# Picking one of eight maps by three bits of its number, with the biases added in PSUM

## The diff under test

The row's choice is now a number from 0 to 7, in three bits. The product with maps 4 to 7 comes first and ScalarE copies it to SBUF; the product with maps 0 to 3 follows in the same bank, and one predicated copy by bit 2 puts it over the other where the bit says so. Two more predicated copies, of two maps and of one, then narrow the four left to one by bits 1 and 0. The eight biases are laid out over all partitions, split into three bf16 parts on GpSimd before the last stage, and added in PSUM by a bf16 product ahead of each product with maps; the transpose of the choice, the product that picks the bias and the sums on GpSimd go. The orders and lags of all engines are new, the extra banks, the order of the last turns and its filler products go, and the constant `dead` (zeros) is now added with the residual.

```diff
-PE_SHARED = {("norm_T", 0): (0, 7), ("sc01", 1): (7, 8), ("norm_T", 1): (8, 10), ("T0", 2): (10, 11), ("queries", 3): (11, 12)}
-ACT_SHARED = {("norm2", 0): (0, 4), ("xTs", 0): (4, 5), ("qs", 0): (5, 6), ("xTs", 1): (6, 8)}
-DVE_SHARED = {("stats2", 0): (0, 4), ("stats2", 1): (4, 5), ("bias0", 2): (5, 7), ("bias2", 2): (7, 8), ("max1", 2): (8, 10), ("max0", 3): (10, 11), ("mix", 4): (11, 12)}
...
+    c[:, C_LOW:C_BIT] = T - 1 - np.arange(T)
+    c[:, C_BIT:C_END] = 2 ** np.arange(3)
...
-        b2 = sb("b2", [T, D])
+        b2 = sb("b2", [128, T * D])
+        b2s = sb("b2s", [128, T * D], BF16)
+        bit = sb("bit", [128, 3], U32)
...
-        (m["w2"][:, :, :], a["w2"]), (m["b2"][:, :], a["b2"]),
+        (m["w2"][:, :, :], a["w2"]), (m["b2"][:, :], a["b2"].rearrange("(o n) -> o n", o=1).to_broadcast([128, T * D])),
...
-    def pool_program(pool, scatter, first):
+    def pool_program(pool, scatter, first, n_late):
         for b in range(first, B):
             scatter(pool, b)
+
+        def then(n, ins):
+            ins.then_inc(s_b2, 1)
+            pool.wait_ge(s_b2, n)
+
+        b2s = m["b2s"]
+        pool.wait_ge(s_late, 16 * n_late)
+        pool.wait_ge(s_gate, 1)
+        pool.wait_ge(s_scat, 16 * B)
+        then(1, nc.gpsimd.tensor_tensor(b2[:, :], b2[:, :], tg[:, 3:4].to_broadcast([128, T * D]), ALU.mult))
+        then(2, nc.gpsimd.tensor_copy(b2s[:, :], b2[:, :]))
+        then(3, nc.gpsimd.tensor_tensor(b2[:, :], b2[:, :], b2s[:, :], ALU.subtract))
+        then(4, nc.gpsimd.tensor_copy(b2s[32:64, :], b2[32:64, :]))
+        then(5, nc.gpsimd.tensor_copy(b2s[64:128, :], b2[64:128, :]))
+        then(6, nc.gpsimd.tensor_tensor(b2[64:128, :], b2[64:128, :], b2s[64:128, :], ALU.subtract))
+        then(7, nc.gpsimd.tensor_copy(b2s[64:96, :], b2[64:96, :]))
+        then(8, nc.gpsimd.memset(b2s[96:128, :], 0.0))
...
-        nc.vector.tensor_scalar(b2[:, :], b2[:, :], tg[0:T, 3:4], None, ALU.mult)
...
         def norm3_T(b, u):
             pe.wait_ge(s["xn3"], b + 1)
-            if b == B - 1:
-                pe.wait_ge(s["pTs"], N * B)
-            elif b == B - 2:
-                pe.wait_ge(s["pk"], 2 * (b - 1) + 1)
-            else:
-                wait(pe, s["x3b"], b)
+            wait(pe, s["pk"], b)
             if b == 0:
                 pe.wait_ge(h["add"], EARLY + LATER)
-            nc.tensor.transpose(row_bank(b)[:, 0:128], xn3[u][:, :], ident).then_inc(s["zT"], 1)
+            nc.tensor.transpose(bR[:, 0:128], xn3[u][:, :], ident).then_inc(s["zT"], 1)
 
         def signature(b, u):
             pe.wait_ge(s["zTs"], b + 1)
-            nc.tensor.matmul(row_bank(b)[:, 0:T], xn3T[u][:, :], sgn[:, :], start=True, stop=True).then_inc(s["sg"], 1)
+            nc.tensor.matmul(bR[:, 0:T], xn3T[u][:, :], sgn[:, :], start=True, stop=True).then_inc(s["sg"], 1)
 
         def maps(k):
             def stage(b, u):
                 if k == 0:
-                    pe.wait_ge(s["hTs"], b + 1)
-                elif b == B - 1:
-                    pe.wait_ge(s["pTs"], N * B)
-                elif b == B - 2:
-                    pe.wait_ge(s["os"], B)
-                elif b == B - 3:
-                    pe.wait_ge(s["sb"], NHF * B)
+                    pe.wait_ge(s["zTs"], b + 1)
+                    pe.wait_ge(s["oh"], b + 1)
                 else:
-                    pe.wait_ge(s["pk"], 2 * b + 1)
-                nc.tensor.matmul(map_bank(b, k)[:, :], xn3T[u][:, :], w2[:, k * HT:(k + 1) * HT, :], start=True, stop=True).then_inc(s["f"], 1)
+                    pe.wait_ge(s["mc"], b + 1)
+                first = HT * (1 - k)
+                nc.tensor.matmul(bF[:, :], onesb[:, :], b2s[:, first * D:(first + HT) * D], start=True, stop=False)
+                nc.tensor.matmul(bF[:, :], xn3T[u][:, :], w2[:, first:first + HT, :], start=False, stop=True).then_inc(s["f"], 1)
             return stage
 
-        def choice_T(b, u):
-            pe.wait_ge(s["oh"], b + 1)
-            nc.tensor.transpose(row_bank(b)[0:T, 0:128], OH[u][:, :], ident).then_inc(s["hT"], 1)
-
-        def picked_bias(b, u):
-            if b == B - 1:
-                pe.wait_ge(s["qs"], B)
-            elif b == B - 2:
-                pe.wait_ge(s["x3b"], b)
-            elif b == B - 3:
-                pe.wait_ge(s["sb"], NHF * B)
-            else:
-                pe.wait_ge(s["pk"], 2 * b + 2)
-            nc.tensor.matmul(choice_bank(b)[:, 0:128], OHT[u][:, :], b2[:, :], start=True, stop=True).then_inc(s["fb"], 1)
-
-        def warm(n):
+        pipeline(pe, B, [
+            (shared(0), 0), (shared(8), 8), (shared(10), 9), (shared(11), 10), (shared(9), 8), (probs_T(0), 8),
+            (heads_T, 9), (shared(6), 7), (probs_T(1), 8), (maps(1), 11), (scores(0), 7), (mixed_T, 9),
+            (shared(4), 6), (probs_T(2), 8), (norm3_T, 10), (probs_T(3), 8), (norm_T, 6), (shared(1), 0),
+            (shared(7), 7), (shared(5), 6), (project, 9), (signature, 10), (scores(1), 7), (weigh(0), 8),
+            (weigh(1), 8), (weigh(2), 8), (weigh(3), 8), (shared(2), 1), (shared(3), 5), (maps(0), 10), (queries, 6)])
...
-            nc.scalar.activation(xn3T[u][:, :], row_bank(b)[:, 0:128], ACT.Copy).then_inc(s["zTs"], 1)
-
-        def choice_T(b, u):
-            act.wait_ge(s["hT"], b + 1)
-            wait(act, s["fb"], b - 1)
-            nc.scalar.activation(OHT[u][:, :], row_bank(b)[0:T, 0:128], ACT.Copy).then_inc(s["hTs"], 1)
+            nc.scalar.activation(xn3T[u][:, :], bR[:, 0:128], ACT.Copy).then_inc(s["zTs"], 1)
+
+        def first_maps(b, u):
+            act.wait_ge(s["f"], 2 * b + 1)
+            wait(act, s["res"], b - 1)
+            nc.scalar.activation(picked[u][:, :, :].rearrange("p t d -> p (t d)"), bF[:, :], ACT.Copy).then_inc(s["mc"], 1)
 
         pipeline(act, B, [
-            (shared("pe0"), 0), (probs_T(0), 2), (shared("norm2"), 0), (norm2, 0), (norm3_T, 4),
-            (probs_T(1), 2), (mixed_T, 3), (shared("xTs"), 0), (norm_T, 0), (probs_T(2), 2), (choice_T, 4),
-            (probs_T(3), 2), (exps(0), 1), (heads, 2), (shared("qs"), 0), (queries, 0), (norm3, 3)])
+            (shared(4), 3), (queries, 3), (shared(6), 4), (norm3, 6), (shared(7), 4), (probs_T(0), 4),
+            (probs_T(1), 4), (norm2, 2), (mixed_T, 5), (shared(1), 1), (norm3_T, 6), (shared(3), 2), (shared(2), 1),
+            (shared(5), 3), (norm_T, 2), (probs_T(2), 4), (probs_T(3), 4), (exps(0), 3), (heads, 4), (first_maps, 6),
+            (shared(0), 0)])
...
         def residual(b, u):
             dve.wait_ge(s["y"], b + 1)
             dve.wait_ge(s["x2b"], b + 1)
-            wait(dve, s["x3b"], b - 1)
+            wait(dve, s["res"], b - 1)
+            wait(dve, s["xn3"], b - 1)
+            nc.vector.scalar_tensor_tensor(out=x3[u][:, :], in0=bB[:, 0:128], scalar=dead[:, b:b + 1], in1=x2b[u][:, :],
+                                           op0=ALU.add, op1=ALU.add).then_inc(s["x3"], 1)
+
+        def stats3(b, u):
+            apart(dve, started)
+            dve.wait_ge(s["x3"], b + 1)
             wait(dve, s["nb3"], b - 1)
-            wait(dve, s["xn3"], b - 1)
-            nc.vector.tensor_tensor(x3[u][:, :], bB[:, 0:128], x2b[u][:, :], ALU.add).then_inc(s["x3"], 1)
-            dve.wait_ge(s["x3"], b + 1)
             then(dve, nc.vector.bn_stats(st3[u][:, :], x3[u][:, :]))
             apart(dve, started)
             nc.vector.bn_aggr(mv3[u][:, :], st3[u][:, :]).then_inc(s["mv3"], 1)
 
         def choose(b, u):
             dve.wait_ge(s["sg"], b + 1)
-            wait(dve, s["hT"], b - 1)
             t = am[u]
-            then(dve, nc.vector.tensor_reduce(t[:, 0, 0:1], row_bank(b)[:, 0:T], AX.X, ALU.max))
-            then(dve, nc.vector.scalar_tensor_tensor(out=t[:, 1, :], in0=row_bank(b)[:, 0:T], scalar=t[:, 0, 0:1], in1=rankrow,
+            then(dve, nc.vector.tensor_reduce(t[:, 0, 0:1], bR[:, 0:T], AX.X, ALU.max))
+            then(dve, nc.vector.scalar_tensor_tensor(out=t[:, 1, :], in0=bR[:, 0:T], scalar=t[:, 0, 0:1], in1=low,
                                                      op0=ALU.is_equal, op1=ALU.mult))
-            then(dve, nc.vector.tensor_reduce(t[:, 2, 0:1], t[:, 1, :], AX.X, ALU.max))
-            nc.vector.tensor_scalar(OH[u][:, :], t[:, 1, :], t[:, 2, 0:1], None, ALU.is_equal).then_inc(s["oh"], 1)
-
-        def pick(k):
-            def stage(b, u):
-                dve.wait_ge(s["f"], 2 * b + k + 1)
-                dve.wait_ge(s["oh"], b + 1)
-                maps = map_bank(b, k)[:, :].rearrange("p (t d) -> p t d", t=HT)
-                own = OH[u][:, k * HT:(k + 1) * HT]
-                spread = lambda t: t.rearrange("p (t o) -> p t o", o=1).to_broadcast([128, HT, D])
-                if k == 0:
-                    wait(dve, s["s2"], 2 * (b - 2) + 1)
-                    nc.vector.tensor_tensor(picked[u][:, :, :], maps, spread(own), ALU.mult).then_inc(s["pk"], 1)
-                else:
-                    dve.wait_ge(s["pk"], 2 * b + 1)
```

(113 more changed lines are left out.)

## The computation

```python
x = x + tanh(g_xattn[0]) * L0_xattn(layernorm(x), ctx, mask)
x = x + tanh(g_ffn[0]) * L0_ffn(layernorm(x))                 # 8 experts, one for each row, and a shared one
x = x + tanh(g_xattn[1]) * L1_xattn(layernorm(x), ctx)        # 16 heads, 77 keys, position bias
x = x + tanh(g_ffn[1]) * L1_ffn(layernorm(x))

def L1_ffn(x):
    scores = einsum('bsd,td->bst', x, sign(tile_sigs))        # T = 8
    idx = argmax(scores, axis=-1)
    all_out = einsum('bsd,tde->bste', x, W) + b
    return take_along_axis(all_out, idx[:, :, None, None], axis=2)[:, :, 0, :]
```

## Where the time went without the edit

| | |
|---|---|
| median of 3 executions | 516.95 us (516.13 to 521.11) |
| the profiled execution: its own time, its span | 518.39 us, 516.6 us |
| PE, DVE, ACT, POOL busy over the span | 93%, 75%, 57%, 67% |
| granted TensorE clock, mean | 0.955 |
| last stage, 300 to 400 us: DVE, POOL, ACT busy | 92.11, 81.62, 70.15 of 100 us |

### Profiler output for the unedited kernel

The page is one execution under the profiler, slowest core; times in us unless marked ns, Lnnn a source line. Parts: engine busy times, 40 slices in busy tenths (PEclk is TensorE's granted clock), DMA queues, the critical chain, the costliest instruction groups (busy, mean ns, idle before and its releaser), DMA issues.

```text
span 516.6 us, 12408 instructions
## 1 busy us (share of the span) xinstructions
PE 478.8 (93%) x3395; PEld 305.8 (59%) x3395; DVE 385.1 (75%) x1178; ACT 296.6 (57%) x979; POOL 346.7 (67%) x813
## 2 busy tenths in 40 slices
PE   6977888888999999789999999999999999999993
PEld 5967776565656666556555555555555555555541
DVE  2879998747444444356999999999999999999852
ACT  3655665411155555257676767767666767676630
POOL 5554787877025555454788878787878787878532
PEclk9979897878999999987999999999999999999997
DMA  9885350013124431100000000000000000000000
GB/s 229 168 117 160 93 162 22 26 51 84 41 78 120 123 87 49 37 17 6 6 22 13 22 13 20 13 22 16 18 22 11 22 13 22 13 17 12 6 8 15
DMA packets 33924, 25.77 MB, mean 50 GB/s; under 512 B 8105, under 2 KB 31281, under 8 KB 33825
## 3 DMA queue, kind: packets, MB, share of 16 engines
q1 hardware_dynamic: 30864, 19.48, 15.6%
q0 software_dynamic: 2272, 4.67, 2.8%
q10 hardware_dynamic: 720, 0.83, 0.7%
HBM read 16.89 MB, written 8.39 MB: 49 GB/s over the span
## 4 chain that ended last, share of the span: by engine, by line
PE 50%; POOL 1%; DVE 1%; issue 0%; POOLq 0%; ACT 0%
PE bank L1413 13%; PE bank L1362 8%; PE bank L1348 8%; PE bank L1338 6%; PE bank L1429 2%; PE bank L1399 2%; PE bank L1334 2%; PE bank L1395 2%; PE bank L1379 1%; PE bank L1383 1%; PE bank L1374 1%; PE bank L1324 1%; PE bank L1418 1%; PE bank L1320 1%; PE bank L1435 1%
## 5 line engine op out<-in xcount | busy, mean ns | idle before, releaser
L1476 ACT ACTIVATE wgu<-wgu,top 128x77 f32<-128x77 f32 x256 | 67.4, 347 | 14.6 <-DVE top L1582 14.5
L1486 ACT ACTIVATE PRT<-bank 128x512 f32<-128x512 f32 (+1 forms) x128 | 54.6, 426 | 31.5 <-PE bank L1348 31.0
L1413 PE MATMUL bank<-w,xn3T 128*128 128x512 f32 x128 | 71.7, 644 | 0.0
L1015 POOL DMA_INDIRECT routed<-ys,to x39 | 37.3, 958 | 43.7 <-DVE ys L1220 22.8
L1348 PE MATMUL bank<-cst,wgu 128*128 128x128 f32 x320 | 60.8, 289 | 2.1 <-ACT wgu L1476 2.1
L1572 DVE TENSOR_TENSOR wgu<-bank,biasQ 128x616 f32<-128x616 f32 x64 | 50.8, 794 | 10.5 <-PE bank L1338 7.5
L1362 PE MATMUL bank<-PRT,VP 128*32 128x128 f32 x1024 | 55.4, 289 | 0.0
L1582 DVE TENSOR_REDUCE top<-wgu 128x8 f32<-128x616 f32 x64 | 50.2, 784 | 1.1
L1338 PE MATMUL bank<-KB,QT 32*128 32x308 f32 x256 | 50.3, 433 | 0.0
L1348 PEld LDWEIGHTS bank<-cst,wgu 128*128 128x128 f32 x320 | 38.1, 143 | 17.4 <-issue 14.4
L1215 DVE TENSOR_TENSOR hid<-actg,bank 128x256 f32<-128x256 f32 x39 | 16.4, 421 | 37.4 <-ACT actg L1128 37.4
(11 more groups left out here) (230 smaller groups left out, 1263.6 us busy)
## 6 DMA issues: line engine op xcount, KB each, us to landing
xs<-sorted_x SPq DMA_DIRECT2D x39, 64.5 KB, 1.9
wgu<-in_wgu SPq DMA_DIRECT2D x4, 512.0 KB
y<-routed SPq DMA_DIRECT2D x32, 64.0 KB, 1.8
out<-res SPq DMA_DIRECT2D x32, 64.0 KB, 1.7
ctxT<-in_ctxT SPq DMA_DIRECT2D x16, 77.0 KB, 3.9
mask<-in_mask SPq DMA_DIRECT2D x16, 77.0 KB, 3.8
wdn<-in_wdn SPq DMA_DIRECT2D x2, 512.0 KB
X<-in_x SPq DMA_DIRECT2D x1, 768.0 KB, 5.7
```

What stands on the lines that cost most here:

```text
L1015: nc.gpsimd.indirect_dma_start(routed, bass.IndirectOffsetOnAxis(ap=to[:, t:t + 1], axis=0), ys[t % WAYS][:, :], None).then_inc(st_y[t % W ...
L1413: nc.tensor.matmul(map_bank(b, k)[:, :], xn3T[u][:, :], w2[:, k * HT:(k + 1) * HT, :], start=True, stop=True).then_inc(s["f"], 1)
L1476: last = nc.scalar.activation(SC[u][:, head, :], SC[u][:, head, :], ACT.Exp, bias=top[u][:, head:head + 1])
L1486: nc.scalar.activation(PT[half][:, k], bP[end][:, 0:k.stop - k.start], ACT.Exp if half else ACT.Copy).then_inc(s["pTs"], 1)
```

## Forecast, written ahead of the run

The prediction took VectorE's work to bound each last-stage turn, with the choice's single bank a second limit of nearly the same length. Its terms summed as 517 less 13 to 14, about 503 us, range 491 to 518.

## Timing with the edit

Run time went down by 3.5%.

The kernel takes 498.59 us (median of 4 executions, 492.85 to 500.96) where the kernel before takes 516.54 us (515.45 to 521.11): ratio 0.9651, 95% interval 0.9595 to 0.9707, so 17.95 us less. What follows therefore goes by the length of a turn in the last stage, which hardly varies, and not by the span.

The account below looks back on a forecast made before the run.

Parts of the forecast that it names:

- VectorE works nearly back to back: Last stage: VectorE nearly always busy, so a turn shrinks only by its net loss, 0.35 to 0.5 us, 8.46 to 8.0.
- The chain through the bank: Last stage: the choice bank's steps, a second limit nearly a turn long, get shorter; no size given.
- About 31 turns: Last stage: the shorter turn, repeated over some 31 turns, saves 11 to 15 us.
- The slower case: Last stage: queued work makes VectorE wait about 0.7 us per selection; turn 8.7 us, about 525 us; slower by over 1%: 0.15.
- GpSimd's splitting of the biases: Before the last stage: an estimated 13 us of GpSimd work fits a hole of 18.48 us, costing nothing or a little.
- The end: Last batches, without extra banks and fillers, perhaps at a lower clock: between 3 us won and 5 us lost.

## Review

### Why the prediction was right in its range and wrong in its mechanism

The main cause: a turn of the last stage is set by a ring, a chain of steps that one batch must have gone through before the next can. It runs through the one PSUM bank of the choice, and it got shorter, from 8.46 to 7.69 us, because the new operations and the new orders of work on the engines together let the first product of the maps start 0.76 us after the last instruction of the argmax and not 1.48 us. Neither does it alone. With the new operations in the old orders the turn was 8.94 us and the kernel took 532.64 us, 3.1% more than the kernel before; with the old operations in the new orders the turn was 8.87 us and the kernel took 533.98 us. Only both together give 7.70 us and 498.59 us.

| turn, us | old orders | new orders |
|---|---|---|
| old operations | 8.46 | 8.87 |
| new operations | 8.94 | 7.70 |

Two engines explain the table. In the old operations the choice must be transposed and copied before the product; the new orders have 2.1 us of exponentials ahead of that copy on ScalarE, and the first product comes 1.94 us after the argmax. In the new operations the product needs only the bits, but in the old orders TensorE is then weighing another batch, and does scores and a weighing between the two products, so the time saved is not taken: the first product comes 1.37 us after the argmax, and the predicated copy out of the bank 4.95 us after it, for 4.82 us before and 4.10 us after.

In the kernel after, the first product waits for TensorE's queue and not for the bits: it starts 0.6 us after they are ready, right behind the weighing of another batch. And part of the turn there goes through GpSimd. A small GpSimd operation of the batch norm takes 1.09 us beside VectorE's subtraction of the row maxima; ScalarE waits for its result (15.1 of 100 us), ScalarE's copy of the probabilities stands behind that, and TensorE waits 2.8 us for the copy, ahead of the transpose that opens the next choice. The chain that the trace follows back from the last instruction passes through this operation (at 444.36 us), the copy (446.15) and the transposes (446.88). With the subtraction left out the operation took 0.55 us, TensorE's wait was gone and the turn was 7.41 us; as 0.69 us of VectorE's work went with it, what the slowed operation costs by itself is not shown.

- **VectorE works nearly back to back, so a turn shrinks only by what it loses, 0.35 to 0.5 us, to 8.0 us.** This step failed. The loss itself was sized well: by the starts of the instructions before, the multiplication, the bias addition and the one-hot took 0.80, 0.26 and 0.28 us, and narrowing and bits take 0.72 and 0.18 us after, 0.44 us less. But in the old orders the same loss lowered VectorE's busy share from 92.11 to 82.80 and lengthened the turn. VectorE's multiplication had filled a stretch in which it would otherwise wait for scores from TensorE (0.89 us), and the narrowing was added to a stretch that lay in the ring. A share of 92% did not say that VectorE set the pace. The Trainium skill, page "Perfetto Trace Analysis", section "Identifying the Most-Contended Engine", says that the engine with the highest occupancy is the one to optimize first, with measures of their own for TensorE and DMA. Among the other engines that picks VectorE here (92.11 of 100 us, GpSimd 81.62, ScalarE 70.15); but with less work on it, in the old orders, the kernel was slower (82.80 us busy, 3.1% more time). The measurement decides: the share alone did not tell what sets the turn.
- **The chain through the bank loses more than it gains, so it gets shorter** (no number was given). Right for the kernel as it was changed (8.46 to 7.69 us), but not for the reason given. The chain's length is not the sum of its operations: what stands ahead of each of them in its engine's queue counts too. The two bf16 bias products, counted as lengthening it, start 0.23 and 0.22 us ahead of the products behind them; with both left out the turn fell by only 0.10 us, to 7.60 us, while TensorE's wait for ScalarE's copy grew from 2.8 to 5.9 us in 100.
- **About 31 turns, 11 to 15 us.** The turn term was under-sized: 0.77 us and not 0.35 to 0.5 us. The first 26 turns alone gave 19.6 us in the profiled executions.
- **The slower case: in-order queues put work between the first product, its copy and the second product, VectorE waits 0.7 us for each selection, a turn of 8.7 us, 525 us.** The old orders do this to the new operations, with a turn of 8.94 us and 532.64 us; VectorE's waits are elsewhere than forecast, 0.28 us for the selection and 0.89 us for the scores. The new orders leave the queries, two groups of transposes and the heads between the two products, which take about as long as ScalarE's copy, and VectorE's wait there is 0.18 us.
- **GpSimd's splitting of the biases, about 13 us, falls into a hole.** Right; no row of the kernel before shows the 13 us. The splitting took 11.70 us, and the first store behind it still waited 0.93 us for VectorE's rows.
- **The end: between 3 us won and 5 us lost.** Right: 2.15 us lost from the 27th batch to the last, with the granted clock down to 0.50 from 475 us on, where the kernel before, which had fillers there, kept 1.00.

That the forecast of 503 us came near the 498.59 us is in part luck: a loss on VectorE of about the forecast size made the kernel slower in the old orders, and the orders chosen with it, whose worth was given no number, turned that into a gain of 0.77 us a turn.

After the change VectorE and the ring are close to each other. With the copy of half the maps moved to VectorE, VectorE had no wait left and the turn was 7.94 us, which puts its own work at about 7.34 us, an estimate from the 0.60 us of the copy; with 0.69 us of subtraction taken from it the turn fell only to 7.41 us. The times of these single executions (489 to 502 us) lie too close to the spread of the kernel itself (492.85 to 500.96 us) to be read more finely than that; the turns, means of 26, can be.

Open ends: TensorE's own work is a rival for the 8.46 us of the kernel before. It is busy 100.00 of 100 us there, with modelled ends, and the chain that the trace follows back lies wholly on it from 300 to 400 us. The products of the kernel after fit into a turn of 7.41 us when the subtraction is left out and take 8.94 us in the old orders, so for them the order sets the turn and not the amount; for the old operations no run shows this. How much of the gain a different order for the old operations could have had was not tried beyond the one order.

### What to carry to other kernels

Before costing a change by the busiest engine, find the ring that sets the turn: take two events of one batch on the same buffer, read the two legs between them off the timeline, and note for each step whether it waits for data or for what stands ahead of it in its queue. Follow it through every engine, also those with room: here a slowed GpSimd operation delayed ScalarE, and ScalarE delayed TensorE. Work that is taken off an engine can turn into a wait, as 0.4 of the 0.69 us of the subtraction did. Where operations change on a ring over several in-order queues, the orders must be chosen anew with them, and an estimate of the one without the other can have the wrong sign.

### What the runs showed of the hardware

A small GpSimd operation, 128x1, took twice as long when VectorE's subtraction with two operands from SBUF ran beside it. In the kernel after, the groups of 300 to 400 us for the two batch norms (busy us, mean ns):

```profile
L1680 POOL TENSOR_TENSOR r<-v3e,power 128x1 f32<-128x1 f32 x13 | 14.2, 1094 | 1.0
L1680 POOL TENSOR_TENSOR r<-v2e,power 128x1 f32<-128x1 f32 x14 | 7.7, 548 | 1.1
```

and in the kernel without the subtraction:

```profile
L1680 POOL TENSOR_TENSOR r<-v3e,power 128x1 f32<-128x1 f32 x14 | 7.7, 548 | 1.1
```

On the timeline the slow one starts at 382.83, while the subtraction runs from 382.75 to 383.52. The Trainium skill, page "SBUF — State Buffer", section "Summary: rules for kernel authors", says that when VectorE has two SBUF inputs and GpSimd reads SBUF, the one that issues second blocks until the first is done; these rows agree with it (1094 ns beside the subtraction, 548 ns without it). GpSimd has room (76.19 of 100 us busy), but its result is waited for: ScalarE waits up to 1.4 us in a turn for the shift worked out from it, and TensorE up to 0.4 us for ScalarE's copy behind that.
